# First expert layer with tiles one step further apart

## The diff under test

In the first layer, step i now turns tile i+3, makes the first products of tile i+1 and the second products of tile i-2. The turned rows' parts have four places there instead of two, and so have the hidden rows' parts. GpSimd's scatters stand nine gathers behind instead of seven. In the second layer the distances stay as they were, but the code that reads the experts is shared: it now reads two packed words at every fourth step, four experts from each.

```diff
-        rowsT = [[[turned_in[2 * l + u][:, 128 * part:128 * (part + 1)].bitcast(F16).rearrange("p (k t) -> p k t", k=KD)
-                   for part in range(2)] for u in range(2)] for l in range(2)]
+        AHEAD, LATER, TURNED = [3, 2], [2, 1], [4, 2]
+        rowsT = [[[home[:, 128 * part:128 * (part + 1)].bitcast(F16).rearrange("p (k t) -> p k t", k=KD) for part in range(2)]
+                  for home in turned_in[4 - TURNED[l]:]] for l in range(2)]
...
+        hidT0 = [[hidT[0][part][:, KD * r:KD * (r + 1)] for part in range(2)] for r in range(4)]
...
                     if w == 0:
-                        loaded[:] = experts_of(0, QUAD + 1) if first else experts_of(i - 1, min(QUAD, left) + 2)
-                    e = loaded[w - 1 if isinstance(i, int) and i < QUAD else w] if not first else None
-                    e_next = loaded[w + 1 if isinstance(i, int) and i < QUAD else w + 2] if left > 0 else None
+                        nexts[:] = experts_of(i + 1, min(QUAD, left)) if left > 0 else []
+                        lo = max(i - later, 0) if isinstance(i, int) else i - later
+                        seconds[:] = experts_of(lo, min(QUAD, QUAD + i - later) if isinstance(i, int) else QUAD)
+                    e = seconds[w - later if isinstance(i, int) and i < QUAD else w] if second else None
+                    e_next = nexts[w] if left > 0 else None
...
                     if left > 0:
                         may_multiply(i + 1)
-                    if left > 1:
-                        may_turn(i + 2, (w + 2) % 4)
-                        turn_rows(i + 2, (w + 2) % 4)
-                    if first:
-                        first_alone(e_next, u)
+                    if left >= ahead:
+                        may_turn(i + ahead, (w + ahead) % 4)
+                        turn_rows(i + ahead, (w + ahead) % 4)
+                    if not second:
+                        first_alone(e_next, u_next, r_next)
                         return
                     find_block(e_next, e, 0)
-                    may_finish(i - 1)
+                    may_finish(i - later)
...
-                    after(dve, s["dn_mm"], i - 1)
-                    hidden_parts(0, hid[:, 0:D], [hidT[u][part][:, 0:KD].rearrange("p k t -> p (k t)") for part in range(2)], i)
+                    after(dve, s["dn_mm"], i - 3)
+                    hidden_parts(0, hid[:, 0:D], [part.rearrange("p k t -> p (k t)") for part in hidT0[i % 4]], i)
...
-                BEHIND = 5 if l else 7
+                BEHIND = 5 if l else 9
```

More of the change, by code:

```diff
@@ L976, in find_block, with first_alone @@
                             find_second(e, k)
-                def first_alone(e, u):
+                def first_alone(e, u, r):
                     for m in range(UB):
@@ L984, in first_alone @@
                         for n in range(m * PER_BLOCK, (m + 1) * PER_BLOCK):
-                            first_product(e, u, n)
+                            first_product(e, u, r, n)
                 def may_turn(i, w):
@@ L1003, in experts, with first_product @@
                 n_first, n_second = UB * len(PASSES) * KD, KW * len(PASSES)
-                def first_product(e, u, n):
+                def first_product(e, u, r, n):
                     m, (w, x), k = n // (len(PASSES) * KD), PASSES[n // KD % len(PASSES)], n % KD
                     last = mm(upP[u][:, m // (UB // 2), m % (UB // 2) * P:(m % (UB // 2) + 1) * P],
-                              weights(e, 0, w, k * UPW[l] + m * P, P), rowsT[l][u][x][:, k],
+                              weights(e, 0, w, k * UPW[l] + m * P, P), rowsT[l][r][x][:, k],
                               start=n % (len(PASSES) * KD) == 0, stop=n % (len(PASSES) * KD) == len(PASSES) * KD - 1)
@@ L1016, in may_finish, with second_product @@
                     pe.wait_ge(s["hidT_ready"], (i + 1) * (4 if l else 2))
-                def second_product(e, u, n):
+                def second_product(e, u, r, n):
                     k, (w, x) = n // len(PASSES), PASSES[n % len(PASSES)]
-                    last = mm(yP[u], hidT[u][x][:, k], weights(e, 1, w, k * D, D), start=n == 0, stop=n == n_second - 1)
+                    last = mm(yP[u], (hidT[u] if l else hidT0[r])[x][:, k], weights(e, 1, w, k * D, D), start=n == 0, stop=n == n_second - 1)
                     if n == n_second - 1:
                         last.then_inc(s["dn_mm"], 1)
+                ahead, later, turned = AHEAD[l], LATER[l], TURNED[l]
                 def step(i, w):
-                    left, u = S - 1 - i if isinstance(i, int) else S, 1 - w % 2
-                    first = isinstance(i, int) and i == 0
+                    left = S - 1 - i if isinstance(i, int) else S
+                    second = not isinstance(i, int) or i >= later
                     if w == 0:
-                        loaded[:] = experts_of(0, QUAD + 1) if first else experts_of(i - 1, min(QUAD, left) + 2)
-                    e = loaded[w - 1 if isinstance(i, int) and i < QUAD else w] if not first else None
-                    e_next = loaded[w + 1 if isinstance(i, int) and i < QUAD else w + 2] if left > 0 else None
+                        nexts[:] = experts_of(i + 1, min(QUAD, left)) if left > 0 else []
[3 more added lines that the diff above has]
+                    e_next = nexts[w] if left > 0 else None
+                    u_next, r_next, u, r = (w + 1) % 2, (w + 1) % turned, (w - later) % 2, (w - later) % 4
                     if l and isinstance(i, int) and i == 1:
@@ L1039, in step @@
                         may_multiply(i + 1)
-                    if left > 1:
-                        may_turn(i + 2, (w + 2) % 4)
-                        turn_rows(i + 2, (w + 2) % 4)
-                    if first:
-                        first_alone(e_next, u)
+                    if left >= ahead:
[3 more added lines that the diff above has]
+                        first_alone(e_next, u_next, r_next)
                         return
                     find_block(e_next, e, 0)
-                    may_finish(i - 1)
+                    may_finish(i - later)
                     for n in range(n_second):
-                        second_product(e, u, n)
+                        second_product(e, u, r, n)
                         if left > 0:
@@ L1053, in step @@
                                     find_block(e_next, e, m // PER_BLOCK + 1)
-                                first_product(e_next, u, m)
-                loaded = []
-                for i in range(2):
+                                first_product(e_next, u_next, r_next, m)
+                nexts, seconds = [], []
+                for i in range(ahead):
                     may_turn(i, i)
@@ L1065, in experts @@
                 may_multiply(0)
-                first_alone(experts_of(0, 1)[0], 0)
+                first_alone(experts_of(0, 1)[0], 0, 0)
                 alone = 3 if l else 1
@@ L1074, in experts @@
                     step(i, i % QUAD)
[L1075 to L1078, removed]
+                e_last = experts_of(S - later, later)
+                for i in range(S - later, S):
+                    may_finish(i)
+                    for n in range(n_second):
+                        second_product(e_last[i - S + later], i % 2, i % 4, n)
             for l in range(2):
@@ L1349, in cut_rest1, with row_parts @@
                 keep_low(6, 1)
-                row_parts(1, 0, 0)
-                row_parts(1, 1, 1)
+                row_parts(1, 0)
+                row_parts(1, 1)
                 cut_high(1, 9)
-            def row_parts(l, i, u):
+            def row_parts(l, i):
                 s = B[l]
                 act.wait_ge(s["xt_mm"], i + 1)
-                after(act, s["up_mm"], 2 * (i - 1))
-                fn(rowsT[l][u][0].rearrange("p k t -> p (k t)"), rowsTP[u], ACT.Copy).then_inc(s["rows_hi"], 1)
+                after(act, s["up_mm"], 2 * (i + 1 - TURNED[l]))
+                fn(rowsT[l][i % TURNED[l]][0].rearrange("p k t -> p (k t)"), rowsTP[i % 2], ACT.Copy).then_inc(s["rows_hi"], 1)
             def experts0():
@@ L1363, in step @@
                 def step(i, u):
-                    if not (isinstance(i, int) and i + 2 >= S):
-                        row_parts(0, i + 2, u)
+                    if i + AHEAD[0] < S:
+                        row_parts(0, i + AHEAD[0])
                     if isinstance(i, int) and i == S - 3:
@@ L1374, in gate @@
                     fn(gate_act[u], upP[u][:, 0, 0:D], ACT.Silu, scale=1 / WS).then_inc(s["hid_a"], 1)
-                row_parts(0, 0, 0)
-                row_parts(0, 1, 1)
+                for i in range(AHEAD[0]):
+                    row_parts(0, i)
                 gate(0, 0)
@@ L1385, in step @@
                 def step(i, u):
-                    if not (isinstance(i, int) and i + 2 >= S):
-                        row_parts(1, i + 2, u)
+                    if i + AHEAD[1] < S:
+                        row_parts(1, i + AHEAD[1])
```

(23 more changed lines are left out.)

## What the kernel has to compute

```python
logits = jnp.einsum('btc,ec->bte', x, router_w)
top_vals, top_idx = jax.lax.top_k(logits, TOP_K)
gates = jax.nn.sigmoid(top_vals)
...
gu = jnp.einsum('nc,ech->neh', xf, gate_up_w)
gate, up = jnp.split(gu, 2, axis=-1)
h = jax.nn.silu(gate) * up
out_all = jnp.einsum('neh,ehc->nec', h, down_w)
moe = jnp.einsum('ne,nec->nc', w_full, out_all).reshape(Bb, Tt, C)
```

## Where the time went without the edit

| | us |
|---|---|
| median of 3 runs | 858.54 |
| lowest, highest | 855.25, 862.62 |
| profiled execution, its own time | 864.46 |
| profiled execution, span | 862.6 |
| PE busy | 797.0 (92%) |
| VectorE busy | 590.4 (68%) |
| ScalarE busy | 397.7 (46%) |
| GpSimd busy | 241.9 (28%) |

### Profiler output for the unedited kernel

How to read it: one execution, slowest core, us unless ns; L and a number is a source line. 1 busy time by engine, 2 the same in 40 slices (tenths; PEclk the granted TensorE clock), 3 DMA queues, 4 the chain that set the end, 5 groups by cost and what they waited for, 6 DMA issues and landing times.

```text
span 862.6 us, 22664 instructions
## 1 busy us (share of the span) xinstructions
PE 797.0 (92%) x8690; PEld 597.6 (69%) x8691; DVE 590.4 (68%) x1394; ACT 397.7 (46%) x767; POOL 241.9 (28%) x201
## 2 busy tenths in 40 slices
PE   8999999798989999989799999999998999999993
PEld 5555666465658888766446666575597999999992
DVE  4555877778957777758667888857797655555552
ACT  3334556563333333234325566667675444444441
POOL 0003000100036777730040000010255644444442
PEclk9996999899999999999899999999998999999997
DMA  9976211315373333359527224244275333333331
GB/s 286 163 91 75 95 45 47 128 56 164 111 225 124 104 98 104 98 161 166 74 39 108 78 95 130 75 157 179 70 224 116 69 71 66 69 71 61 67 60 22
DMA packets 72353, 91.49 MB, mean 106 GB/s; under 512 B 14704, under 2 KB 57712, under 8 KB 72272
## 3 DMA queue, kind: packets, MB, share of 16 engines
q1 hardware_dynamic: 58112, 62.19, 30.0%
q0 software_dynamic: 13728, 27.94, 13.0%
q10 hardware_dynamic: 432, 0.26, 0.1%
HBM read 60.86 MB, written 17.56 MB: 91 GB/s over the span
## 4 chain that ended last, share of the span: by engine, by line
PE 70%; DVE 12%; DMA 5%; issue 5%; ACT 4%; SPq 1%; POOL 1%; POOLq 0%; DVEq 0%; ACTq 0%
PE bank L1008 18%; PE bank L1021 15%; PE bank L760 6%; PE bank L780 4%; PE bank L915 4%; PE bank L726 3%; PE bank L606 3%; PE bank L556 3%; PE bank L993 3%; PE bank L927 2%; DVE arena L1852 2%; DVE neg_max L1557 2%; PE bank L745 1%; PE bank L774 1%; DVE att L1571 1%
## 5 line engine op out<-in xcount | busy, mean ns | idle before, releaser
L1021 PE MATMUL bank<-arena 128*128 x1218 | 281.9, 274 | 3.0 <-DVE arena L1865 1.4
L1557 DVE TENSOR_REDUCE neg_max<-bank 128x2 f32<-128x512 f32 (+1 forms) x180 | 117.4, 685 | 33.2 <-PE bank L726 33.2
L1399 ACT ACTIVATE arena<-bank,router_b 128x128 f32<-128x128 f32 x312 | 88.3, 371 | 110.0 <-DMA router_b<-in_exp_b 92.0
L1021 PEld LDWEIGHTS bank<-arena 128*128 128x128 f16 x1218 | 119.4, 98 | 11.8 <-issue 9.9
L1008 PE MATMUL bank<-att,arena 128*128 128x128 f16 x960 | 107.0, 221 | 0.3 <-issue 0.3
L1235 ACT ACTIVATE arena<-bank 128x1024 f32<-128x1024 f32 x96 | 96.4, 1024 | 10.5 <-PE bank L745 10.5
L1008 PE MATMUL bank<-attT,arena 128*128 128x128 f16 x912 | 99.3, 219 | 0.0
L1008 PE MATMUL bank<-arena 128*128 128x128 f16 x1128 | 96.9, 222 | 2.0 <-issue 2.0
L2018 POOL DMA_INDIRECT out<-arena,put_i x39 | 67.4, 1728 | 109.3 <-DVE arena L1878 85.0
L1008 PEld LDWEIGHTS bank<-att,arena 128*128 x960 | 92.9, 99 | 6.6 <-issue 0.4
L1008 PEld LDWEIGHTS bank<-attT,arena 128*128 x912 | 86.6, 98 | 5.6
(11 more groups left out here) (223 smaller groups left out, 1354.4 us busy)
## 6 DMA issues: line engine op xcount, KB each, us to landing
arena<-arena SPq DMA_DIRECT2D x96, 128.0 KB, 5.1
arena<-in_exp_up SPq DMA_DIRECT2D x16, 512.0 KB, 3.9
arena<-in_exp_b SPq DMA_DIRECT2D x39, 128.0 KB, 2.9
arena<-in_ctxT SPq DMA_DIRECT2D x8, 512.0 KB, 6.9
arena<-in_exp_dn SPq DMA_DIRECT2D x16, 256.0 KB, 4.1
xn_d<-arena POOLq DMA_DIRECT2D x8, 512.0 KB, 5.1
arena<-y_d SPq DMA_DIRECT2D x8, 512.0 KB, 9.7
arena<-in_exp_dn SPq DMA_DIRECT2D x4, 1024.0 KB, 5.6
```

Source lines behind the costliest of these rows:

```text
L1021: last = mm(yP[u], hidT[u][x][:, k], weights(e, 1, w, k * D, D), start=n == 0, stop=n == n_second - 1)
L1399: last = fn(hid[:, k * P:(k + 1) * P], upP[u][:, half, (k % 4) * P:(k % 4 + 1) * P], ACT.Relu, bias=b1_col[u][:, k:k + 1], scale=1 / WS)
L1557: v.tensor_reduce(neg_max[u][:, column(m * HM):column(m * HM) + 2 * HM - 1:2], mx[m % 2].rearrange("p (h k) -> p h k", h=HM), AX.X, ALU.ma ...
```

## Expected

GpSimd's gathers and scatters were taken to bound the first layer, TensorE the second. From 858.5 us, 0.5 us gained by removed waits and 3 us added by reading gave 861 us, range 853 to 867.

## Timing with the edit

Change in run time: +0.94%.

The changed kernel takes 865.13 us (median of 16 runs, 861.28 to 873.14), the kernel before 857.12 us beside it (16 runs, 853.68 to 862.78). The ratio is 1.0094, 95% interval 1.0069 to 1.0119: about 8 us slower.

A forecast was written before the change was run, and what follows sets the result against it.

The forecast's parts named there:

- the reading in the second layer: Second layer, TensorE the bound: unpacking from two register loads adds 0.3 us in each of ten places, plus 3 us.
- in the first layer the reading would not count: First layer: GpSimd's gathers and scatters, 2.62 us a tile, set the end, so no reading cost was added there.
- the removed waits: First layer: TensorE's short waits on VectorE within a step, at most 0.41 us in 10, go; gain 0 to 1 us.
- The count of issues: First layer, GpSimd: from the first scatter 86 issues before, 84 after, 1.31 us each; the end stays at 377 us.
- A fully exposed second load: Slower case: second load exposed in full, 1 us in each of ten places, 868 us; slower by over 1% 0.08.

## Review

### Why the prediction came out as it did

**The direction and the range were right, the size was short.** Forecast were 861 us from 858.5 us (2.5 us slower, range 853 to 867), measured 865.13 us against 857.12 us, 8 us slower. That is 0.94%, within the 1% to which the prediction gave 0.88, but the interval (1.0069 to 1.0119) reaches past it. The main cause of the loss is the second packed word that TensorE's stream reads at every fourth step. With one word again in the second layer alone, the changed kernel's ratio to the kernel before fell from 1.0094 to 1.0006; with one word in both layers and the new distances kept it was 1.0000 (857.17 us against 857.42 us); and with only the second word added to the kernel before, in both layers, it was 1.0106 (867.54 us against 857.42 us).

**Mis-sized: the reading in the second layer.** It was put at 0.3 us in each of ten places, 3 us, a third to a half of the 0.74 us by which the two steps around the old reading were longer than two plain ones. It measures 0.71 us in a steady group: these two steps go from 11.73 to 12.44 us, where two plain ones take 11.04 us. So the second word cost as much as all that the old reading seemed to cost, and taken in full, 0.74 us in ten places, the term would have been 7.4 us. In the first layer it is the same: with one word the two steps around the reading took 0.81 us more than plain ones (2.71 and 2.54 against 2.22 us each), and the second word added 0.79 us. Of the old cost only 0.15 us shows as idle before the turning, with two words 0.94 us; what the rest of the old cost is made of was not tested, for no run took the first word out. Undoing the second reading in the second layer alone took about 7.5 us off the changed kernel; adding it there alone to the kernel before gave ratio 1.0056, 4.8 us on 857.01 us. The Trainium skill, page "DMA: Bandwidth & Descriptors", section "Latency and other measured facts", gives a floor of about 600 ns for a `tensor_load`; if the reading of a word is one, the trace agrees, with 0.79 us for the second word and its first digit.

**The step that failed: in the first layer the reading would not count.** The prediction summed it for the second layer only, since in the first GpSimd was the bound at 2.62 us a tile, 10.4 to 10.5 us for four. But a TensorE group there went from 9.85 to 10.48 us, which is GpSimd's own pace, so TensorE no longer catches up with it. Gathered rows lie waiting (the gather of those turned at 305.75 us was issued at 297.14 us), and when the last gather is out, TensorE is still that far behind. The scatters at the end then wait for results, 0.98 to 1.80 us before each of six, and the last stands 18.7 us after the last gather instead of 11.3. From its first gather to the end of its last scatter the layer took 139.2 us instead of 134.4; with the new distances and one word it took 136.1 us, so about 3 us of this are the reading's. A run that added the second word to the kernel before in the first layer alone took 863.53 us against 857.01 us, 5.9 us more by its ratio of 1.0069. In the changed kernel's total, though, these 3 us can't be seen: with two words in the first layer and one in the second it took 856.9 us, with one in both 857.17 us, each with an interval of about 0.3% on either side.

**Right in the total, in part by luck: the removed waits are worth nothing by themselves.** The prediction gave the distances 0 to 1 us, because GpSimd's stream of gathers and scatters sets the end of the layer. With one word read in both layers (every fourth tile of the first layer then took its neighbour's first matrix, which is the same work), steps fell to 2.22 us and a group to 9.69 us, TensorE then stood waiting for gathered rows near the end, and the total ratio was 1.0000 (0.9971 to 1.0028). The count of issues was right too, the first scatter came 23.2 us after the first gather instead of 21.2. What the count left out is the way from the last gather to the last scatter, one step longer with the new distances: 15.1 us in that run, 11.3 us before. By the traces it makes the layer about 2 us longer, where 0 to 1 us shorter was forecast, and the stage between the layers about 2 us shorter (240.2 against 242.0 us), which was not forecast. The Trainium skill, page "DMA: Bandwidth & Descriptors", same section, gives a first-byte latency of about 1 us to DMAs of the GpSimd path, and puts it down to GpSimd's work on each. Here GpSimd is busy about 1 us with an issue (0.96 to 1.00 us in the rows of the first layer shown above), with 0.30 us between two; no row shows when the first byte arrives.

**The bounds of the other side.** A fully exposed second load, 1 us in each of ten places, was the slower case, with 868 us and 0.08 for anything slower by over 1%. In price it was the nearer one (0.71 to 0.79 us). Added up from the single traces of the two kernels, the change is 4.8 us in the first layer (about 1.7 us for the distances, 3.1 us for the reading), less 3.5 us between the layers (238.5 against 242.0 us), and 1.6 us from the second layer's first turned tile to the end (245.7 against 244.1 us): 3 us, where 8 us were measured. Part of the gap is that the profiled execution of the changed kernel, 862.15 us, was 3 us faster than its median. Another part is a wait of 4.08 us for gathered rows early in the second layer of the kernel before, against 0.79 us in the changed one: with one word in the second layer alone the longest idle time at that place was 1.15 us, and the same stretch took 239.2 us, 6.5 us less than with two. Between the layers, the kernels with the new distances lack a stretch of 3 to 7 us at the lower clock; how much of the 3.5 us that makes, and its cause, were not tested. So the total loss and its cause are shown. How it divides is less sure: in the changed kernel some 7.5 of the 8 us go with the second layer's reading, but added to the kernel before, the readings cost 4.8 us in the second layer and 5.9 us in the first.

### What to carry to other kernels

A register read in TensorE's own stream is work on TensorE, though no row shows it as busy: look for "issue" time before the first matmul of every n-th step, and price a second read at the full cost of the first, not at a share of it, unless a trace shows that part of it is hidden. When two engines run at nearly the same pace, slowing the faster one to the other's pace costs time although it was not the bound: compare the time of a whole group of steps with the other's, not its waits. A loss in one stage can be won back in a wait of a later one, so a stage's length and the total have to be measured separately. When code is shared between two stages to change one of them, look at what the other one now does more.

### What the runs showed of the hardware that was not expected

Reading a second packed word on TensorE added 0.79 us in both layers (2.71 to 3.50 us for the reading step in the first, 0.15 to 0.94 us of issue time in the second). In the second layer the full gap, 0.88 to 0.95 us, stands before the five readings inside the loop; in the group behind the loop, where the place of the word is a constant, the two steps were 0.62 us longer than with one word. At the same time the unpacking of an eighth digit showed nothing (3.50 against 3.51 us).

The profile put that idle time in the first layer down to a VectorE result (1.13 us, "DVE arena L1895") that the step does not wait for; in the second layer, the same gap is called issue.

A stretch of some 3 to 7 us in which the granted clock fell from 1.00 to 0.50 while TensorE was busy throughout stands between the layers in all four traces with the old distances and in none of four with the new ones, with the same program in that stretch.
